# A transformer block on eight cores: head sums as added transposes on TensorE, head and token norms along the partitions, and a new order of all engines

**Profiler page.** How to read it: one execution, slowest core, us unless ns; L and a number is a source line. 1 busy time by engine, 2 the same in 40 slices (tenths; PEclk the granted TensorE clock), 3 DMA queues, 4 the chain that set the end, 5 groups by cost and what they waited for, 6 DMA issues and landing times.

```text
span 123.2 us, 2015 instructions; the slowest of 8 cores (120.1 to 123.2 us)
## 1 busy us (share of the span) xinstructions
PE 96.3 (78%) x706; PEld 88.8 (72%) x706; DVE 83.0 (67%) x162; ACT 67.3 (55%) x181; POOL 67.2 (55%) x90
## 2 busy tenths in 40 slices
PE   5966299789608937964778989799999999999900
PEld 5942276769508936953667879799999999999900
DVE  0072299969999999979998997879945972100110
ACT  1225307997077216516689788688577533644320
POOL 4044069989996891587447658446643614521020
PEclk9999959999975699999999999999999999999995
DMA  1669971000000000000000000000000100100101
GB/s 62 121 146 320 274 264 72 6 0 0 0 0 3 0 3 0 5 0 3 0 0 0 0 5 0 0 0 0 5 0 0 43 5 5 43 0 0 48 0 48
DMA packets 3452, 4.56 MB, mean 37 GB/s; under 512 B 368, under 2 KB 2160, under 8 KB 3440
## 3 DMA queue, kind: packets, MB, share of 16 engines
q1 hardware_dynamic: 2864, 3.88, 10.4%
q10 hardware_dynamic: 576, 0.52, 1.8%
HBM read 3.88 MB, written 0.52 MB: 36 GB/s over the span
## 4 chain that ended last, share of the span: by engine, by line
PE 32%; DVE 10%; ACT 3%; POOL 3%; issue 3%; POOLq 1%; DVEq 0%; ACTq 0%
PE ffn_ps L965 7%; PE ffn_ps L963 7%; PE misc_ps L985 6%; PE qkv_ps L965 4%; PE qkv_ps L963 4%; DVE xn L774 2%; DVE attn_ps L729 2%; PE ffn_ps L939 2%; PE qkv_ps L939 1%; ACT attn_sq L574 1%; POOL arg_mid L404 1%; DVE gate_act L794 1%; POOL rstd_mid L410 1%; DVE gate_act L787 1%; PE misc_ps L845 1%
## 5 line engine op out<-in xcount | busy, mean ns | idle before, releaser
L841 PE MATMUL ffn_ps<-ident 128*128 128x128 f32 x138 | 20.3, 300 | 2.2 <-POOL ident L373 1.5
L841 PEld LDWEIGHTS ffn_ps<-ident 128*128 128x128 f32 x138 | 19.1, 214 | 3.1 <-POOL ident L373 1.5
L302 POOL TENSOR_TENSOR kv_prods<-qkv_sb 128x1024 f32<-128x1024 f32 x4 | 11.4, 2847 | 3.9 <-DVE qkv_sb L695 3.9
L610 ACT ACTIVATE h_act<-ffn_ps,columns_sb 128x256 f32<-128x256 f32 x21 | 9.9, 473 | 6.1 <-PE ffn_ps L965 6.0
L963 PE MATMUL ffn_ps<-gate_act_hi,h_hi 128*128 128x256 f32 x44 | 11.8, 295 | 0.0
L884 PE MATMUL attn_ps<-w_prods,ident 128*128 128x128 f32 x48 | 8.0, 321 | 4.5 <-DVE attn_u L743 4.5
L334 POOL TENSOR_TENSOR gate_act_lo<-gate_act,gate_act_hi 128x256 fp32r<-128x256 f32 x10 | 7.5, 754 | 7.0 <-ACT gate_act_hi L598 3.8
L334 POOL TENSOR_TENSOR h_act_lo<-h_act,h_act_hi 128x256 fp32r<-128x256 f32 x11 | 8.1, 741 | 5.8 <-DVE h_act_hi L799 4.1
L884 PEld LDWEIGHTS attn_ps<-w_prods,ident 128*128 128x128 f32 x48 | 7.4, 234 | 5.3 <-DVE attn_u L743 4.7
L965 PE MATMUL ffn_ps<-gate_act_lo,h_hi 128*128 128x256 f32 x44 | 11.2, 283 | 0.0
L963 PE MATMUL ffn_ps<-h_act_hi,h_hi 128*128 128x256 f32 x40 | 10.2, 284 | 0.0
(11 more groups left out here) (128 smaller groups left out, 303.3 us busy)
## 6 DMA issues: line engine op xcount, KB each, us to landing
h_full<-in_h_t SPq DMA_DIRECT2D x2, 1024.0 KB, 15.9
xs<-in_x ACTq DMA_DIRECT2D x4, 128.0 KB, 7.9
f_full<-in_f_t SPq DMA_DIRECT2D x1, 512.0 KB, 14.1
out<-x SPq DMA_DIRECT2D x4, 128.0 KB, 1.8
w_sb<-in_w SPq DMA_DIRECT2D x1, 320.0 KB, 12.0
wqk_sb<-in_wqk SPq DMA_DIRECT2D x1, 256.0 KB, 4.1
rows_sb<-in_rows SPq DMA_DIRECT2D x1, 134.0 KB, 8.8
columns_sb<-in_columns SPq DMA_DIRECT2D x1, 8.5 KB, 5.1
```

Source lines behind the costliest of these rows:

```text
L302: compute.tensor_tensor(kv_prods[:, t % KV_RING, :].rearrange("p (e d h) -> p e d h", d=HD, e=HD), k_ap, v_ap, ALU.mult).then_inc(kv_prods ...
L610: nc.scalar.activation(act_full[name][:, p % 2, j, :], ffn_bank(name, p, j), ACT.Gelu, scale=scale[:, j:j + 1]).then_inc(full_ready[name], 1)
L841: nc.tensor.matmul(ffn_ps[:, FFN_BANKS - 1, 0:PT], ident[:, :], ident[:, :], start=True, stop=True)
```

**Starting point.**

| | before |
|---|---|
| median of 3 runs | 124.14 us |
| fastest | 123.48 us |
| span of the profiled execution (slowest core) | 123.2 us |
| spans of the eight cores | 120.1 to 123.2 us |
| busy: TensorE / VectorE / ScalarE / GpSimd | 96.3 / 83.0 / 67.3 / 67.2 us |
| mean granted TensorE clock of the slowest core | 0.948 |
| HBM read / written | 3.88 / 0.52 MB |

**Computes.**

```python
x = x + layernorm(attn_ref(layernorm(x)))          # x: 8 x 1024 tokens, 128 features
x = x + layernorm(ffn_ref(layernorm(x)))

def attn_ref(x):                                    # 16 heads of 8; nothing crosses tokens
    xn = rms(x, g1);  Q, K, V = xn @ Wq.T, xn @ Wk.T, xn @ Wv.T
    Q1, Q2 = split(elu(Q)); K1, K2 = split(elu(K))
    kv1, kv2 = sum_h K1[h,e] V[h,d] * SCALE, sum_h K2[h,e] V[h,d] * SCALE
    attn = sum_e Q1[h,e] kv1[e,d] - lmb * sum_e Q2[h,e] kv2[e,d]
    attn = 0.8 * rms(attn, g2)                      # per head
    attn = rms(attn, g3) + attn                     # per token
    return gelu(attn @ W1.T) @ W2.T + attn

def ffn_ref(x):                                     # ternary weights times a scale per row
    h = silu(lin(x, w1)) * lin(x, w2)               # 128 -> 512
    h = gelu(lin(h, h1)); h = gelu(lin(h, h2))      # 512 -> 512, twice
    return lin(h, w3)                               # 512 -> 128
```

**Change tried.**

- The k-v products of a tile lie as (h, e, d). TensorE transposes their eight 128x128 blocks, adding all into one PSUM tile (`added_transposes`); the copy of it (`kv_t`) is multiplied by a constant 128x64 matrix `fold`, which adds the two heads that are left and applies SCALE and lambda. The w sums are the same added transposes, so the attention is there with its features on the partitions.
- Head and token norms work on that transposed form: sums by a matmul with constant 0/1 blocks (`head_ones`, `token_ones`), then ScalarE's Ln and Exp on 128x256. The transpose of `attn_3` goes.
- x is normalised on VectorE before its transpose; g1 is applied in the copy out of PSUM; the weights are reordered, not centred by a matmul.
- `w_hi` comes by a DMA from `w_full`, not by copies on VectorE and ScalarE.
- All eight PSUM banks are assigned by a table (`BANK_USES`), and idle matmuls by another (`IDLE_MATMULS`: 42 of them, before 69).
- The last pair is normalised, added and stored a tile at a time, with ScalarE's Ln and Exp in place of GpSimd's power.
- All lists are new. ScalarE takes the roots (Ln and Exp of heads and tokens) of pairs 0, 1 and 2, then the Gelu table and three MLP Gelus, then the other table for the roots of pair 3, then the Gelu table for the FFN. There are five table loads.

```diff
-            def kv_sums(t):
-                dve.wait_ge(kv_prods_ready[t], 1)
-                sums = nc.vector.tensor_reduce(kv_sb[:, t, :], kv_prods[:, t % KV_RING, :].rearrange("p (g h) -> p g h", h=H),
-                                               X_AXIS, ALU.add)
...
+            def added_transposes(to, source):
+
+                blocks = KV * H // PT
+                for b in range(blocks):
+                    last = nc.tensor.matmul(to, source[:, b * PT:(b + 1) * PT], ident[:, :], is_transpose=True,
+                                            start=(b == 0), stop=(b == blocks - 1))
+                return last
...
+            def kv_fold(p):
+                take_bank("kv", p)
...
+                for t in tiles(p):
+                    last = nc.tensor.matmul(kv_of(t), kv_t[:, token_columns(t)], fold[:, :], start=True, stop=True)
+                last.then_inc(kv_ps, 1)
...
+            def head_sums(p):
...
+                nc.tensor.matmul(to[:, 0:PTOK], head_ones[:, :], root_t[:, columns_of(p)], start=True, stop=True
+                                 ).then_inc(head_ps, 1)
...
+            for n in names:
+                sp.wait_ge(w_loaded[n], 16)
+                sp.dma_start(w_hi[n][:, :].bitcast(f32), w_full[n][:, :]).then_inc(w_hi_ready[n], 16)
...
+            def scale_in(p):
+                dve.wait_ge(rstd_ready["in"], p + 1)
+                for t in tiles(p):
+                    last = nc.vector.tensor_scalar(xn[:, t, :], xs[:, t, :], in_stats[:, t, 0:1],
+                                                   ln_rstd["in"][:, t:t + 1], ALU.subtract, ALU.mult)
+                last.then_inc(x_scaled, 1)
...
+            load_table(EXP_AND_LN); reorder("v"); copy_x_t(0); lambda_exp(); relu(0); v_copy(1); exp(0); relu(1)
+            v_copy(3); exp(1); rests(0); relu(2); exp(2); v_copy(5); copy_kv_t(1); rests(1); kv_copy(3)
+            copy_x_t(3); copy_kv_t(2); rests(2); kv_copy(5); v_copy(7); squares(0); relu(3); exp(3); squares(1)
+            head_ln(0); head_exp(0); squares(2); head_ln(1); head_exp(1); head_ln(2); head_exp(2); copy_kv_t(3)
+            token_ln(0); token_exp(0); token_ln(1); kv_copy(7); token_exp(1); token_ln(2); token_exp(2)
+            load_table(GELU_AND_TANH); mlp_gelu(0); mlp_gelu(1); mlp_gelu(2); load_table(EXP_AND_LN); squares(3)
+            block_squares(0); block_squares(1); head_ln(3); head_exp(3); block_squares(2); mid_squares(0)
+            mid_squares(1); mid_squares(2); token_ln(3); token_exp(3); xn2_high(0); load_table(GELU_AND_TANH); tanh(0, 0)
...
+            def with_ffn(exact):
+                mlp_up(0); w_transposes(6); mlp_up(1); mlp_up(2); w_transposes(7); mlp_down(0); mlp_down(1)
+                head_sums(3); mlp_down(2); token_sums(3); transpose_xn2(0); transpose_xn2(1); up("f1", 0, 0, exact)
+                up("f1", 0, 1, exact); mlp_up(3); up("f2", 0, 0, exact); up("f2", 0, 1, exact)
```

More of the change, by code:

```diff
@@ L41, in layer_program @@
     EXP_AND_LN, GELU_AND_TANH = "natural_log_exp_and_others", "gelu_and_others"
+    KV_PRODUCTS_ON_POOL = (1, 3, 5, 7)
+    W_PRODUCTS_ON_POOL = (3, 5, 7)
+    KV_PRODUCTS_ON_DVE = [t for t in range(TILES) if t not in KV_PRODUCTS_ON_POOL]
+    W_PRODUCTS_ON_DVE = [t for t in range(TILES) if t not in W_PRODUCTS_ON_POOL]
+    BANK_USES = [
[18 rows of a table added]
+    IDLE_MATMULS = {
+        ("x_t", 0): 14, ("qk", 0): 3, ("x_t", 1): 1, ("qk", 1): 4, ("kv_t", 0): 2, ("kv", 1): 2, ("token", 3): 9,
+        ("xn2_t", 0): 4, ("xn2_t", 1): 2, ("f1", 0, 0): 1,
+    }
     x_v = x.rearrange("(p t) f -> p t f", p=PT)
@@ new lines, in layer_program @@
+        neg_ready, exp_ready, elu_ready = sem("neg_ready"), sem("exp_ready"), sem("elu_ready")
+        v_copied = sem("v_copied")
+        kv_prods_by_pool, kv_prods_by_dve = sem("kv_prods_by_pool"), sem("kv_prods_by_dve")
+        kv_t_ps = sem("kv_t_ps")
+        kv_t_ready = each("kv_t_ready", PAIRS)
+        kv_ps = sem("kv_ps")
+        kv_copied = sem("kv_copied")
+        w_prods_by_pool, w_prods_by_dve = sem("w_prods_by_pool"), sem("w_prods_by_dve")
+        attn_ps = sem("attn_ps")
+        squares_ready = sem("squares_ready")
@@ new lines, in layer_program @@
+        head_ps, head_ln_ready, head_rstd_ready = sem("head_ps"), sem("head_ln_ready"), sem("head_rstd_ready")
+        attn_2_ready = sem("attn_2_ready")
+        token_squares_ready = each("token_squares_ready", PAIRS)
+        token_ps, token_ln_ready, token_rstd_ready = sem("token_ps"), sem("token_ln_ready"), sem("token_rstd_ready")
+        token_gain_ready = each("token_gain_ready", PAIRS)
+        attn_3t_ready = each("attn_3t_ready", PAIRS)
+        mlp_ps, mlp_ready = sem("mlp_ps"), sem("mlp_ready")
@@ L210, in layer_program @@
+        block_ps, x1_ready = sem("block_ps"), sem("x1_ready")
+        xn2_ready = each("xn2_ready", PAIRS)
         xn2_t_ps = sem("xn2_t_ps")
@@ L229, in columns_of @@
             return slice(p * PTOK, (p + 1) * PTOK)
[L232 to L242, removed]
@@ new lines, in wait_v_copy, with wait_kv_copy, bank, y_use @@
+        def wait_v_copy(engine, t):
+            if t in KV_PRODUCTS_ON_POOL:
+                engine.wait_ge(v_copied, KV_PRODUCTS_ON_POOL.index(t) + 1)
+        def wait_kv_copy(engine, t):
+            if t in W_PRODUCTS_ON_POOL:
+                engine.wait_ge(kv_copied, W_PRODUCTS_ON_POOL.index(t) + 1)
+        def bank(*use):
+            return ps[:, [b for b in range(BANKS) if use in BANK_USES[b]][0], :]
+        def y_use(t):
+            return ("y", t if t // PAIR == PAIRS - 1 else t - t % PAIR)
@@ new lines, in tile_of, with wait_bank_read @@
+        def tile_of(to, t):
+            return to[:, (t % PAIR) * E:(t % PAIR + 1) * E]
+        def wait_bank_read(pe, use):
+            uses = [u for u in BANK_USES if use in u][0]
+            if uses.index(use) == 0:
+                return
+            what, p, *j = uses[uses.index(use) - 1]
+            if what in ("x_t", "kv_t"):
+                pe.wait_ge(dict(x_t=x_t_ready, kv_t=kv_t_ready)[what][p], 1)
+            elif what == "v":
+                for t in tiles(p):
+                    wait_v_copy(pe, t)
+                    if t in KV_PRODUCTS_ON_DVE:
+                        wait_kv_products(pe, t)
+            elif what == "kv":
+                for t in tiles(p):
+                    wait_kv_copy(pe, t)
+                    if t in W_PRODUCTS_ON_DVE:
+                        wait_w_products(pe, t)
+            elif what == "rests":
+                pe.wait_ge(flag_ready, 1)
+            elif what == "y":
+                pe.wait_ge(out_ready, p // PAIR + 1 + p % PAIR)
+            elif j:
+                reader = dict(f1=silu_ready, f2=full_ready["gate"], h1=full_ready["h1"], h2=full_ready["h2"])[what]
+                pe.wait_ge(reader, NC * p + j[0] + 1)
+            else:
+                reader = dict(qk=elu_ready, attn=attn_2_ready, head=head_ln_ready, token=token_ln_ready,
+                              mlp=mlp_ready, block=x1_ready, xn2_t=xn2_lo_ready)[what]
+                pe.wait_ge(reader, p + 1)
@@ L324, in take_token_gains @@
-        def take_token_gains(engine, compute, p):
-            engine.wait_ge(attn_2_ready[p], 1)
-            engine.wait_ge(gains_ready, 2)
-            compute.tensor_tensor(attn_2g[:, pair(p), :], attn_2[:, pair(p), :],
-                                  token_gain[:, None, :].broadcast_to([PT, PAIR, E]), ALU.mult
-                                  ).then_inc(attn_2g_ready[p], 1)
+            engine.wait_ge(v_ps, p + 1)
+            if t in KV_PRODUCTS_ON_POOL:
+                wait_v_copy(engine, t)
+                v = v_sb[:, t, :]
+            else:
+                for other in tiles(p):
+                    wait_v_copy(engine, other)
+                v = tile_of(bank("v", p), t)
@@ new lines, in kv_of @@
+        def kv_of(t):
+            return bank("kv", t // PAIR)[:, (t % PAIR) * KV:(t % PAIR + 1) * KV]
+        def take_w_products(engine, compute, t):
+            p = t // PAIR
+            engine.wait_ge(kv_ps, p + 1)
+            if t in W_PRODUCTS_ON_POOL:
+                wait_kv_copy(engine, t)
+                kv = kv_sb[:, t, :]
+            else:
+                for other in tiles(p):
+                    wait_kv_copy(engine, other)
+                kv = kv_of(t)
+            q_ap = qk_sb[:, t, 0:E].rearrange("p (e h) -> p e h", e=HD)[:, :, :, None].broadcast_to([PT, HD, H, HD])
+            kv_ap = kv.rearrange("p (e d) -> p e d", d=HD)[:, :, None, :].broadcast_to([PT, HD, H, HD])
+            compute.tensor_tensor(prods[:, t, :].rearrange("p (e h d) -> p e h d", e=HD, h=H), q_ap, kv_ap, ALU.mult
+                                  ).then_inc(w_prods_by_pool if t in W_PRODUCTS_ON_POOL else w_prods_by_dve, 1)
@@ new lines, in take_tokens, with take_normalise_mid @@
+        def take_tokens(engine, compute, p):
+            engine.wait_ge(token_gain_ready[p], 1)
+            at = columns_of(p)
```

(173 more changed lines are left out.)

751 lines of the change are left out of this document (327 added, 424 removed), and 26 rows, old and new, of tables (BANK_USES, FFN_USES).

**Predicted.** VectorE was taken to bound the kernel until the first gate chunk, with ScalarE's order a second bound of the same size, and TensorE after about 78 us. Sum: 60 + 47 + 3 + 6 = 116 us, 8 times in 10 between 110 and 121.5.

**After the run.** The kernel now needs 13.1% less time.

The kernel takes 107.68 us (median of 4 runs, 107.12 to 107.91), against 124.02 us before: a ratio of 0.869, interval 0.865 to 0.873. One of the four runs of before took 500.9 us; it is in the median (123.90 us without it) and left out of the ratio.

What follows compares the result with a forecast made beforehand.

Steps and rivals of the forecast that it cites:

- VectorE bounds the front: Until the first gate chunk, at 66.60 us in the kernel before, VectorE is full while TensorE has gaps.
- Two groups of reductions, 9.7 and 3.8 us: Work leaving VectorE for TensorE: the eight sums over heads, 9.7 us, and two w sums, 3.8 us.
- Full: VectorE's claimed state before the first gate chunk in the kernel before: busy 9.96 of 10 us.
- Net about 7.5 us off the path: VectorE's balance before the first gate chunk, bringing that chunk near 60 us, not 66.6.
- 6 us of new work: VectorE normalises x, reorders two weights, takes one more product, multiplies whole token pairs in the token norm: estimated 6 us.
- ScalarE's chain behind the third pair's roots: Second bound before the FFN: three table loads, three Gelus, fourth pair's roots, six sums of squares; some 14 us from near 46.
- 0.283 us each at most: Claimed price on TensorE of each added transpose, eight a tile, that replaces VectorE's sums.
- The sixteen rounds: Rounds of eight added transposes each, claimed to take up to 36 us of TensorE in front of the FFN.
- the case against it: No gain: TensorE's transposes and ScalarE's chain wait for each other; first gate chunk at 66 to 68 us, kernel 123 to 125.
- 3 us for gating that lags: Allowance in the FFN because gating of the first two pairs cannot keep up with TensorE: 3 us.
- the forecast had 50 us: First gate chunk to last down projection: 45 us of FFN, 2 of fourth pair's MLP and transposes, 3 of gating lag.
- The tail: Stretch after the last down projection, which was to end near 110 us; claimed to keep its 6 us.

**Why the prediction was wrong in size.**

The direction was right and the gain was twice the forecast: 16.3 us where 8 were forecast. The main cause of the shorter time is that VectorE, which in the kernel before was busy over 90% of the time from 30 us until the FFN began, has 16.6 us less to do before the first gate chunk (35.50 us of work, 52.13 before), so that this chunk comes at 53.4 us, not at 66.6. It was shown from two sides. With the sums over the heads put back on VectorE and TensorE's clock kept up by idle matmuls, the kernel took 117.6 us, not 107.7, and the chain that ended last lay on VectorE from 16.8 to 37.5 us. With nothing changed but the operand place of VectorE's nine products (in SBUF, as before, not in PSUM), it took 113.4 us, against 107.5 us for the same kernel, copies included, that reads PSUM. The two are not to be added: they act on the same list.

Point by point:

- **VectorE bounds the front; the forecast said so, and it was right.** Two groups of reductions, 9.7 and 3.8 us, left VectorE. That the first counted on the path is shown by the 9.9 us which it costs to put it back; the second was not put back alone. "Full" held from 30 us on only: over the whole 66.6 us VectorE worked 52.1.
- **"Net about 7.5 us off the path" is the step that failed.** Measured, it is 16.6 us of VectorE's work and 13.2 us of time. The forecast took 13.5 us of sums off and put 6 us of new work on. Two things were missing from it. The cast of the first weights, 2.4 us on VectorE, also left (put back with its two partners on ScalarE, and nothing else, it costs the kernel after 1.4 us of time). And VectorE's instructions held 10.3 us of waits behind GpSimd in the kernel before and 4.5 us in the kernel after, 5.8 us less. The groups of the kernel before showed them, as products that took 1,756 and 1,587 ns in the mean and 1,219 and 1,208 at their shortest, and I did not ask why. The 6 us of new work was nearly right: 13.5, 2.4 and 5.8 us off, and 16.6 us net, leave 5.1, and what the forecast named (x normalised, two weights reordered, one more product, the token products) took 5.3 us without its waits. With this step alone put right, the first gate chunk at 53.4 us and not 60, the forecast's sum is 109.4 us, below its range.
- **ScalarE's chain behind the third pair's roots: right in length, wrong in place.** It was put at 14 us and took 13.1 us (from the end of the third pair's roots at 39.8 us to the first tanh at 52.9 us). It was to begin near 46 us and began at 39.8. Of the 7.1 us by which its end came earlier than forecast, 6.2 are that start and 0.9 the length. What brought the third pair's roots forward was not tested apart; up to them the chain lies on TensorE.
- **The price of an added transpose was read wrongly, "0.283 us each at most".** That is the length of one; in a row they come every 0.109 us. The sixteen rounds cost 14 us of TensorE (128 times 0.109), not up to 36. It did no harm to the sum, only to the case against it. But that case had the right engine: TensorE paces the front of the kernel after from 16.7 to 37.2 us, and with the transposes as ordinary matmuls, two instructions each, the kernel took 121.4 us. The price of this term decides most of the gain.
- **3 us for gating that lags: not there.** From the first gate chunk to the last down projection the forecast had 50 us; it took 46.5, with TensorE idle for 0.1 us. Against the kernel before this stretch is 4.1 us shorter. More of the attention work is done ahead of it (404 TensorE instructions in this stretch before, 391 after, which at 0.116 us each is 1.5 us), TensorE stands still for 1.0 us less, and its slow start is gone: before, its first 95 instructions took 13.4 us, 0.141 us each. In the six runs on the kernel after it stayed at 46.3 to 46.5 us, so neither the sums nor the operands nor the casts made it. That the new order did is likely and not shown.
- **The tail kept its length:** 6.0 us before, 5.5 after, for 6 forecast. The fifth table load lies beside TensorE's last projections.
- **The forecast added up parts of a span and called the sum the kernel's time.** The parts miss by 6.6, 3.5 and 0.5 us, 10.6 in all. Against the measured time the miss is 8.3 us, because 107.68 us is 2.3 us above the span of 105.4 that the measured parts add up to. That the error looks smaller is luck.

The time of the forecast in the order of its sum was 60, 50 and 6 us; measured 53.4, 46.5 and 5.5.

**What to carry to other kernels.**

When an engine is full, list all that it does up to the event that matters, and compare that list before and after; a balance of the two or three operations that the change is about misses casts, and waits that hide inside instructions. A group whose mean is well above its shortest instruction is a question to ask before any sum is made. And the price of a TensorE instruction is the time from one start to the next in a row, not its listed length.

**What the hardware showed that I had not expected.**

VectorE and GpSimd exclude each other for whole instructions when VectorE reads two tensors from SBUF while GpSimd reads SBUF: a VectorE product of 1.21 us took 2.98 us behind GpSimd's, GpSimd's of 1.95 us took up to 3.0 us, and with one operand in PSUM both kept 1.22 and 1.95 us although they ran at the same time. One-operand reductions of VectorE (1.21 us each) were never longer beside GpSimd's products. The Trainium skill states it in "SBUF — State Buffer", section "SBUF: two separate sides": the pair of ports that the two share is "an exclusive lock, not a bandwidth split", taken by a VectorE instruction with two SBUF inputs or in a 2-port mode. The trace agrees, by the 5.9 us between the two runs that differ in the operand's place alone. The two scalings of x that took 3.19 us at 12.3 us, and not 0.60, while GpSimd was on a product and then on another instruction, would fit its second case; no run here tests that.

An fp32 transpose is one instruction, and accumulates in PSUM like any matmul: eight of them, 128x128, added into one tile, took 0.87 us at full granted clock (2.4 GHz), and the same sum by ordinary fp32 matmuls took 16 instructions and 1.78 us. The Trainium skill puts one 128x128 transpose, measured in bf16, at about 275 ns in a kernel ("TensorE: Matmul & The Clock Gate", section "Part 4: PE-mode transpose"). The listed length of one in fp32 here is 282 ns, and 0.109 us is what one costs in a row.
